# Cross-attention order: where projection, value turn and the turn of the maxima stand in TensorE's program

**Profiler page.** The page is one execution under the profiler, slowest core; times in us unless marked ns, Lnnn a source line. Parts: engine busy times, 40 slices in busy tenths (PEclk is TensorE's granted clock), DMA queues, the critical chain, the costliest instruction groups (busy, mean ns, idle before and its releaser), DMA issues.

```text
span 516.3 us, 10998 instructions
## 1 busy us (share of the span) xinstructions
PE 417.6 (81%) x3787; PEld 307.6 (60%) x3788; DVE 302.5 (59%) x891; ACT 267.2 (52%) x610; POOL 205.7 (40%) x288
## 2 busy tenths in 40 slices
PE   2788888777776569998999999497999969999940
PEld 1466566554443357887888887343566647777730
DVE  4778777632664685777777773565933323454424
ACT  4565655347776507776777777345732213333310
POOL 1322222204785635555553000030047743676640
PEclk9999999987888759999999999879999998999985
DMA  5940000002899967677762000000041124777729
GB/s 189 303 110 1 0 0 1 1 0 64 234 246 266 296 195 175 180 183 186 196 172 73 7 5 5 1 1 0 1 148 54 58 64 126 231 235 235 218 72 288
DMA packets 50353, 62.20 MB, mean 120 GB/s; under 512 B 7317, under 2 KB 46773, under 8 KB 48693
## 3 DMA queue, kind: packets, MB, share of 16 engines
q1 hardware_dynamic: 38528, 37.89, 25.7%
q0 software_dynamic: 4864, 20.43, 14.1%
q10 hardware_dynamic: 6912, 3.25, 2.7%
HBM read 43.68 MB, written 20.73 MB: 125 GB/s over the span
## 4 chain that ended last, share of the span: by engine, by line
PE 47%; DVE 16%; issue 10%; ACT 8%; POOL 7%; DMA 6%; SPq 4%; ACTq 1%; DVEq 0%; POOLq 0%
PE bank L709 6%; POOL sorted_in L1191 6%; PE bank L698 5%; PE bank L1281 3%; PE bank L671 3%; PE bank L410 2%; DVE mx L776 2%; PE bank L733 2%; PE bank L1282 2%; DMA qparts<-qpart 2%; PE bank L389 2%; PE bank L434 2%; PE bank L1211 2%; SPq L633 2%; PE bank L397 2%
## 5 line engine op out<-in xcount | busy, mean ns | idle before, releaser
L848 ACT ACTIVATE prob<-bank 77x512 f32<-77x512 f32 x128 | 74.3, 595 | 22.9 <-PE bank L698 22.7
L776 DVE TENSOR_REDUCE mx<-bank 128x5 f32<-128x385 f32 (+1 forms) x96 | 55.3, 580 | 19.3 <-PE bank L671 16.4
L1196 POOL DMA_INDIRECT routed<-t_y,t_no x48 | 46.4, 966 | 32.5 <-DVE t_y L1065 27.3
L698 PE MATMUL bank<-qst,kst 99*77 99x128 bf16 x512 | 50.5, 222 | 1.0 <-DMA qst<-mT 0.8
L1191 POOL DMA_INDIRECT sorted_in<-h_rows,pos_s x32 | 31.1, 970 | 40.0 <-issue 40.0
L698 PEld LDWEIGHTS bank<-qst,kst 99*77 99x77 bf16 x512 | 38.7, 116 | 8.5 <-ACT prob L848 4.3
L377 POOL TENSOR_TENSOR qkv<-qkv,rn 128x256 f32<-128x256 f32 x32 | 19.1, 628 | 61.6 <-DVE rn L296 61.6
L671 PE MATMUL bank<-kst,qst 96*128 96x77 bf16 x512 | 35.9, 207 | 7.9 <-ACT vals L555 3.7
L1058 DVE TENSOR_TENSOR t_act<-bank,t_sg 128x128 f32<-128x128 f32 x48 | 14.0, 291 | 41.7 <-ACT t_sg L1150 41.6
L1146 ACT COPY t_hT<-bank 128x128 f32<-128x128 f32 x48 | 12.7, 265 | 49.5 <-PE bank L1272 43.4
L633 POOL DMA_DIRECT2D qst<-qparts x36 | 18.2, 505 | 45.3 <-DMA kst<-kparts 34.0
(11 more groups left out here) (176 smaller groups left out, 1034.3 us busy)
## 6 DMA issues: line engine op xcount, KB each, us to landing
qst<-qparts POOLq DMA_DIRECT2D x36, 256.0 KB, 3.5
t_w<-in_expert_w SPq DMA_DIRECT2D x48, 192.0 KB, 2.5
qparts<-qpart SPq DMA_DIRECT2D x16, 384.0 KB, 8.0
kst<-kparts POOLq DMA_DIRECT2D x36, 154.0 KB, 3.7
kparts<-kpart SPq DMA_DIRECT2D x16, 231.0 KB, 8.0
sorted_in<-in_fill SPq DMA_DIRECT2D x1, 3168.0 KB, 15.2
t_row<-sorted_in ACTq DMA_DIRECT2D x48, 66.0 KB, 1.9
qst<-qparts SPq DMA_DIRECT2D x12, 256.0 KB, 7.1
```

Of the source, the lines that this page charges most:

```text
L698: i = pe.matmul(bank[2 + n % 2][0:KEYS, c * S:(c + 1) * S], kst[r][0:SHIFT_ROWS, h, t * KEYS:(t + 1) * KEYS], qst[r][0:SHIFT_ROWS, h, t * ...
L776: v.tensor_reduce(mx[:, b % JA, h0:h1], bank[n % 2][:, 0:(h1 - h0) * KEYS].rearrange("p (h k) -> p h k", k=KEYS), AX.X, ALU.max, negate=Tr ...
L848: a.activation(prob[n % PROBS][:].rearrange("p c t -> p (c t)"), bank[2 + n % 2][0:KEYS], ACT.Exp, scale=SCORE_SCALE).then_inc(s["expd"], 1)
L1196: p.indirect_dma_start(out=routed, out_offset=bass.IndirectOffsetOnAxis(ap=t_no[r][:].bitcast(U32), axis=0), in_=t_y[r][:], in_offset=None ...
```

**Old kernel.**

| what | value |
|---|---|
| time, median of 3 runs | 519.94 us (517.55 to 520.44) |
| time of the profiled execution | 518.09 us |
| its span | 516.3 us |
| TensorE matmuls busy | 417.6 us, 81% of the span |
| VectorE busy | 302.5 us, 59% |
| ScalarE busy | 267.2 us, 52% |
| chain that ended last | TensorE 47%, VectorE 16%, ScalarE 8% |
| 128 exponentials of the stage | 74.3 us on ScalarE, 595 ns each |
| 93 reductions for the maxima | 53.7 us on VectorE, 580 ns each |

**Reference program.**

```python
v, k, q = (_feature_map(x, fm_w, fm_b) for x in (v, k, q))   # 16 features a head
scores = jnp.einsum('nqhd,nkhd->nhqk', q, k) / jnp.sqrt(jnp.float32(EMBED))
attn = jax.nn.softmax(scores, axis=-1)
out = jnp.einsum('nhql,nlhd->nqhd', attn, v)
out = out.reshape(N, S, HEADS * EXP_DIM)
return out @ fc_w.T + fc_b
```

**Modification.** In the step of second shifted scores (u == 1), TensorE now projects sequence b-3, turns the values of b-2 and, in even sequences, turns the maxima, all ahead of the attention matmuls of b-1. Before, the first two stood in the last step of a sequence and the turn of the maxima in the first. The turn now writes into bank 4, one of the two attention banks, in place of bank 7. VectorE's add, divide and statistics move behind the first of the three maxima, and ScalarE's copy of the turned maxima moves one step later.

```diff
         FC, MT = slice(2 * P, 3 * P), slice(3 * P, 3 * P + S // 2)
+        MT_BANK = AV_BANK[0]
...
                 if g > 0:
                     pe.wait_ge(s["mT"], g)
-                b = g * JA + JA - AHEAD
-                if b >= 3:
-                    pe.wait_ge(s["x2"], b - 2)
-                pe.transpose(bank[7][:, MT].bitcast(BF16), mpart[:].rearrange("p j a h -> p (j a h)"),
+                pe.transpose(bank[MT_BANK][:, MT].bitcast(BF16), mpart[:].rearrange("p j a h -> p (j a h)"),
                              ident_b[:]).then_inc(s["mTp"], 1)
...
                 if u == 0 and b >= 2:
                     pe.wait_ge(s["avs"], b - 1)
+                if u == 0 and b % JA == 0:
+                    pe.wait_ge(s["mT"], min((b + AHEAD) // JA, NA))
...
-                pe.wait_ge(s["mT"], min((b + 2 + AHEAD) // JA, NA))
...
                 shifted(n)
+                if u == 1 and b >= 3:
+                    project(b - 3)
+                if u == 1 and b >= 2:
+                    turn_values(b - 2)
+                if u == 1 and b % JA == 0 and (b + AHEAD) // JA - 1 < NA:
+                    turn_shift((b + AHEAD) // JA - 1)
                 if u == 1 and b >= 1:
                     for k in range(4):
                         attend(4 * (b - 1) + k)
                 if u != 1 and b + AHEAD < B:
                     scores(b + AHEAD, (0, None, 1, 2)[u])
-                if u == 0 and b % JA == 0 and (b + AHEAD) // JA - 1 < NA:
-                    turn_shift((b + AHEAD) // JA - 1)
                 if u == 2 and b >= 2:
                     turn_back(b - 2)
-                if u == 3 and b >= 1:
-                    turn_values(b - 1)
-                if u == 3 and b >= 2:
-                    project(b - 2)
+            project(B - 3)
+            turn_values(B - 2)
...
                     if b + AHEAD < B:
                         maxima(b + AHEAD, u)
+                    if u == 0 and b >= 3:
+                        add_attention(b - 3)
+                    if u == 0 and b >= 2:
+                        divide(b - 2)
+                    if u == 0 and b >= 3:
+                        statistics(b - 3)
                 if b % JA == JA - 1 and b + AHEAD < B:
                     parts((b + AHEAD) // JA)
-                if b >= 2:
-                    add_attention(b - 2)
-                if b >= 1:
-                    divide(b - 1)
-                if b >= 2:
-                    statistics(b - 2)
+            add_attention(B - 3)
+            divide(B - 2)
+            statistics(B - 3)
...
-                a.copy(mT[g % 2][:], bank[7][:, MT].bitcast(BF16)).then_inc(s["mT"], 1)
+                a.copy(mT[g % 2][:], bank[MT_BANK][:, MT].bitcast(BF16)).then_inc(s["mT"], 1)
...
-                if u == 0 and b % JA == 0 and (b + AHEAD) // JA - 1 < NA:
+                if u == 1 and b % JA == 0 and (b + AHEAD) // JA - 1 < NA:
                     copy_shift((b + AHEAD) // JA - 1)
```

More of the change, by code:

```diff
@@ L744, in pe_phase3 @@
             for _ in range(5):
-                pe.matmul(bank[AV_BANK[0]][:, 0:2 * P], ident[:], fcw[:].rearrange("p k f -> p (k f)"), start=True, stop=True)
+                pe.matmul(bank[AV_BANK[1]][:, 0:2 * P], ident[:], fcw[:].rearrange("p k f -> p (k f)"), start=True, stop=True)
             for n in range(STEPS):
```

**Outcome.** New time over old: 1.0132, so slower.

| | before | after |
|---|---|---|
| time, median of 10 executions each | 519.32 us (515.07 to 524.28) | 525.73 us (521.69 to 528.65) |
| span of the profiled execution | 516.3 us | 528.4 us |
| TensorE matmuls busy | 417.6 us, 81% | 428.5 us, 81% |
| idle ahead of the shifted scores' weight loads | 8.5 us | 23.1 us |
| one pair of sequences, late in the stage | 8.28 us | 8.66 us |

The ratio is 1.0132, with an interval of 1.0087 to 1.0178: slower by about 6.4 us. The profiled execution of after took 530.22 us, longer than any of the ten, so its span isn't compared with the medians; stretches of it are compared with those of the profiled execution of before.

The account below looks back on a forecast made before the run. The prediction took TensorE as close to full in the attention stage, with a new 4.34 us loop through ScalarE. About 4 us for 14 pairs, plus 3 for the last four sequences, less 1 at the end, gave +6: 526 us, range 517 to 531.

Parts of the forecast that it names:

- the wait of the turn of the maxima: In the attention stage: 13 waits, 7.0 us, 0.54 us in the mean; the change was to remove most of it.
- The length of the loop: Attention stage, TensorE and ScalarE in series: 1.83 + about 0.07 + 0.99 + 1.45 = 4.34 us a sequence, 8.7 us a pair.
- Half a microsecond of idle TensorE a sequence: Attention stage: TensorE was to idle about half a microsecond in each sequence, in two waits for exponentials.
- The share of the projection: Projection and value turn, 0.99 us together, had filled ScalarE's time before and now come behind the second shifted scores.
- The pairs: Pairs of sequences in the attention stage: 14 pairs at about 0.3 us each were to cost about 4 us more.
- The last four sequences: End of the attention stage, without maxima scores to fill TensorE: about 0.7 us more each, 3 us (estimate).
- the drain: Final divide and projection after the last sequences: a microsecond was to come back there.

**Why the prediction was right.**

Predicted were 526 us and a loss; measured were 525.73 us and a ratio of 1.0132 (1.0087 to 1.0178).

**The main cause.** The change lines the value turn up in series with ScalarE. After the attention matmuls ScalarE copies the sums and runs two exponentials with a copy between them, the second shifted scores wait for the last of these, and the value turn and the projection now follow those scores, ahead of the next attention matmuls. Each sequence then takes 4.31 to 4.35 us, where a sequence without a wait took 3.83 before. With the value turn alone moved back out of this series, and all else of the change kept, the kernel took 512.8 us and a pair of sequences 7.81 us in place of 8.66.

The same run lost the slow start of the stage, told below: its first two intervals between copies of the sums took 7.6 us in place of 12.0. So it shows that the value turn's place costs the time. It does not split that time between the series and the start.

**The gain was real, and smaller.** The prediction said that the wait of the turn of the maxima, 7.0 us over 13 waits, would mostly go. It did: the turn's move into the attention bank alone made the kernel before faster by 6.3 us (512.81 against 519.14). The other moves cost about twice that, and the two leave +6.4 us.

**The length of the loop.** The prediction added 1.83 us of ScalarE, 0.07 for the release, 0.99 for value turn and projection, and 1.45 to the next copy: 4.34 us. The trace shows 4.35 and 4.31. Half a microsecond of idle TensorE a sequence was forecast; the idle time ahead of the shifted scores' weight loads grew by 14.6 us over 32 sequences, 0.46 each. Two runs confirm that it is a loop and no slower TensorE. Moving one copy of ScalarE's a step later, with TensorE's order untouched, brought a sequence from 4.3 to 4.14 us. And the waits can be filled for nothing: the same eleven maxima matmuls added to each sequence left the changed kernel at 525.27 us, while they made the kernel before slower by 0.8%.

**The share of the projection.** The prediction said that value turn and projection together had filled ScalarE's time before, and charged both to the loop. For the value turn that is shown, for the projection it isn't. With the projection alone put back into the last step the kernel still took 523.4 us, since its weight loads then idled 0.41 us for ScalarE's copy of the second turn, a time that the value turn had covered. With the value turn alone put back the loss was gone. The length of the loop came out right all the same, since in the changed order both do stand in the loop.

**The terms of the sum.** In the profiled executions the stage, from the first copy of the attention sums to the last, grew by 9.6 us. The pairs were to cost 4 us more: the 25 intervals from the third copy to the 28th grew by 3.0. The last four sequences were to cost 3: they grew by 2.5, from 14.0 to 16.5 us. A microsecond was to come back at the drain: from the last copy to the last attention add it was 4.8 us before and 4.6 after, so 0.2 of it came.

**A term of 4 us was left out.** The first two intervals between copies took 12.0 us in place of 8.0. The sum has nothing for them, and they cost as much as its largest term. There TensorE waits 1.8 us, 1.0 more than before, for the DMA of the turned maxima, and its granted clock then stood at 0.50 from 204.0 to 210.8 us. Had TensorE been busy with the same work all that time, half the clock would have cost 3.4 us, half of 6.8 (an estimate, and an upper bound). The DMA's later start isn't the whole reason for the wait: with the turn of the maxima alone moved it was 1.0 us, and with the value turn alone put back there was none. It was 1.1 to 1.8 us in the four kernels whose value turn stands behind the second shifted scores, and the clock fell in those four alone. Their first interval took 6.2 to 6.5 us, that of the other four 3.8 to 4.3. No run splits this between the wait and the clock.

**Luck in the size.** The forecast had 6 us and the medians differ by 6.4, yet the profiled execution of the changed kernel grew by 12.1 us: 9.6 in the stage, 0.5 behind it, and 2.0 ahead of it, where the change moved nothing (the first exponential starts at 196.9 us and not at 194.9). That execution took 530.22 us, 4.5 more than the median, so how much of the start stands in the median isn't known. With 4 us left out, two terms too large and a return that did not come, the mechanism is confirmed, but the agreement to 0.3 us is chance.

**What to carry to other kernels.**

Before moving work behind a wait, write down the cycle that runs through all engines and back, not the busy time of the fullest one: work that stood between a producer and its consumer was covering that latency, and where it goes decides which latency it joins. TensorE's busy share was 81% before and after, and the matmul rows showed only 2.5 us of waits for exponentials; the idle time ahead of the weight loads (8.5 to 23.1 us) and ahead of ScalarE's copy (13.2 to 35.9 us) gave them away. A change made of several moves should be timed one move at a time: here one alone gains 6.3 us, and one other turned the whole into a loss. The first iterations of a stage should be looked at apart from its steady state: here two intervals of 31 held 4.0 of the 9.6 us.

**What the runs showed of the hardware.**

The granted clock fell at the start of the stage in all four profiles of kernels in which the value turn stands behind the second shifted scores (to 0.50 from 204 to 210 us in the changed kernel; means between 200 and 205 us of 0.57, 0.67 and 0.82 in the ones with ScalarE's copy of the second turn a step later, with the matmuls added after the change, and with the projection put back), and stayed at 1.00 from 200 us through 220 in the other four. TensorE had idled for the DMA of the turned maxima for 1.8, 1.6, 1.4 and 1.1 us where it fell, and for 1.0, 0.8, 0 and 0 us where it stayed. The order is the same, but 1.1 and 1.0 us lie so close that the runs don't show this wait to be the cause.

In two kernels with that start, the longer executions are those with the lower granted clock in the mean over the execution. The changed kernel's three shortest of ten, 521.69 to 522.58 us, had 0.934 to 0.938, and its two longest, 528.59 and 528.65, had 0.922 and 0.919. With ScalarE's copy a step later the three shortest of ten, 518.05 to 519.19 us, had 0.927 to 0.931, and the other seven, 521.10 to 524.46, had 0.915 to 0.928. The kernel before shows no such order: 516.23 us at 0.930 and 520.79 at 0.937. Where in these executions the clock fell was not recorded, except for the profiled one of each.

The Trainium skill, page "TensorE: Matmul & The Clock Gate", section "What's actually happening", says that the throttled state is the default and that activity releases it. The trace agrees with the way back: at 0.50 TensorE was busy for the whole of 204 to 210 us, and the clock then rose to 1.00. What exactly tips it over at the start, the runs leave open.
